# Reordering the last five macros of a graph attention layer, and splitting the last segment sums by columns

### What is the reference?

```python
hf = nfeat @ W_fc
el, er = per-head dots of hf with attn_l and attn_r
e = leaky_relu(el[src] + er[dst], 0.2)
m = segment_max(e, dst)
ex = exp(e - m[dst])
denom = segment_sum(ex, dst)
gat = segment_sum(ex / denom[dst] * h[src], dst) + bias
out = gat + hf / (indeg + 1)
h_e = segment_sum(efeat @ W_e + b_e, dst) / max(indeg, 1)
result = layernorm(x + out + h_e)
```

### What does the change do?

The loop now covers macros 1 to 46, and macros 47 to 51 are written out. In them each engine has its own order:

- TensorE: `to_edges(u)` comes ahead of the loads of the bank numbers (except for the last macro). In macro 47 nothing is turned for macro 49 afterwards; from macro 48 on `turn_el(u + 1)` stands behind `to_edges(u)`, where it stood at the end of the slot before. `maxima_to_nodes(u + 1)` stands between the halves of `sums(u)` (in macro 50 `turn_runs` stands between the first quarter and the second), where it stood ahead of all of them.
- ScalarE: the weights of macro u come ahead of both copies of the turned one-hots of macro u + 1.
- VectorE: the node numbers are loaded ahead of the maxima, the ring addresses after the exponents; the exponents of u are no longer interleaved with the run parts of u + 1, which stand between the halves of the products (macros 48, 49) or behind them (macro 50).
- Last macro: both banks are cleared, the 129 columns of edge features and the one are summed for all 16 columns (`edge_sums`), then the 136 columns of products and weights (`node_sums`).

```diff
-        LOOPS = (NM - 4) // RING
+        LOOPS = (NM - 6) // RING
+        LAST = LOOPS * RING + 1
...
+            def edge_sums(m, r, round_m, banks):
 
                 pe.wait_ge(ef_loaded[r], round_m)
                 pe.wait_ge(onehots_widened, m + 1)
+                pe.wait_ge(sums_added, m * MC + 1)
+                with pe.If(banks[MC] < 1):
+                    for bank_ in ps_main:
+                        nc.tensor.matmul(bank_[:, 0:ROW], zeros_b[:, 0:P], zeros_b[:, 0:ROW], start=True, stop=False,
+                                         skip_group_check=True)
+                    for c in range(MC):
+                        o = ps_main[0][:, 0:HF] if c == 0 else ps_pair[:, bass.ds(banks[c] * BANK, HF)]
+                        nc.tensor.matmul(o, S[:, r, c, :], rows[:, r, c, 0:HF], start=False, stop=True, skip_group_check=True)
+
+            def node_sums(m, r, banks):
+
                 pe.wait_ge(weight_columns_ready, m + 1)
                 with pe.If(banks[MC] < 1):
                     for c in range(MC):
                         if c % QC == 0:
                             pe.wait_ge(products_ready, m * MC + (c + QC))
...
+                        o = ps_main[0][:, HF:ROW] if c == 0 else ps_pair[:, bass.ds(banks[c] * BANK + HF, ROW - HF)]
+                        nc.tensor.matmul(o, S[:, r, c, :], rows[:, r, c, HF:ROW], start=False, stop=True,
                                          skip_group_check=True).then_inc(columns_summed, 1)
...
+            u, v = LAST, LAST + 1
+            to_edges(u)
+            banks = bank_values(u)
+            turn_runs(v)
+            turn_S(v, v % RING)
+            maxima_to_nodes(v, v % RING)
+            sums(u, u % RING, (u // RING + 1) * G16, banks)
+            for u in range(LAST + 1, NM - 2):
+                v = u + 1
+                to_edges(u)
+                banks = bank_values(u)
+                turn_el(v, v % RING)
+                turn_S(v, v % RING)
+                turn_runs(v)
+                sums(u, u % RING, (u // RING + 1) * G16, banks, slice(0, MC // 2))
+                maxima_to_nodes(v, v % RING)
+                sums(u, u % RING, (u // RING + 1) * G16, banks, slice(MC // 2, MC))
+            u, v = NM - 2, NM - 1
+            to_edges(u)
+            banks = bank_values(u)
+            turn_S(v, v % RING)
+            turn_el(v, v % RING)
+            sums(u, u % RING, (u // RING + 1) * G16, banks, slice(0, QC))
+            turn_runs(v)
+            sums(u, u % RING, (u // RING + 1) * G16, banks, slice(QC, 2 * QC))
+            maxima_to_nodes(v, v % RING)
+            sums(u, u % RING, (u // RING + 1) * G16, banks, slice(2 * QC, MC))
+            banks = bank_values(v)
+            to_edges(v)
+            edge_sums(v, v % RING, (v // RING + 1) * G16, banks)
+            node_sums(v, v % RING, banks)
...
+            for u in range(LAST + 1, NM - 1):
+                v = u + 1
+                stage_er(u)
+                take_el(v, v % RING)
+                act.wait_ge(fac_exponent_ready, u + 1)
+                nc.scalar.activation(fac[:, :], fd[:, :], ACT.Exp).then_inc(fac_ready, 1)
+                place_starts(v)
+                weights(u, u % RING)
+                place_ST(v, 0)
+                place_ST(v, 1)
+                masks(v)
+                if v < NM - 1:
+                    starts(v + 1)
+                widen(v, v % RING)
...
+            slot(LAST, LAST % RING, True)
+            for u in range(LAST + 1, NM):
+                soft = Chain(dve, soft_steps, u * SOFT)
+                ks, k0 = node_maxima(u, soft, True, columns(ENG.DVE, ktab, u - 1, MC + 1, KD))
+                add_in(u - 1, ks)
+                exponents_at(u, u % RING, soft)
+                exponents_sloped(soft)
+                exponents_below(soft)
+                exponents_clipped(soft)
+                gs = columns(ENG.DVE, gtab, u, MC, GMAX)
+                if u < NM - 2:
+                    rescale(u, soft, k0, True)
+                    run_maxima(u + 1)
+                    products(u, u % RING, gs, slice(0, MC // 2))
+                    run_parts(u + 1)
+                    products(u, u % RING, gs, slice(MC // 2, MC))
+                else:
+                    rescale(u, soft, k0, True)
+                    products(u, u % RING, gs)
+                    if u < NM - 1:
+                        run_maxima(u + 1)
+                        run_parts(u + 1)
```

More of the change, by code:

```diff
@@ L355, in columns @@
                 skip_runtime_bounds_check_because="the tables are counts that end at the shapes' numbers of tiles")[1]
-        LOOPS = (NM - 4) // RING
+        LOOPS = (NM - 6) // RING
+        LAST = LOOPS * RING + 1
+        assert LAST == NM - 5
         def raw_rows(c, a, n, words):
@@ L590, in bank_values @@
                 return columns(ENG.PE, btab, m, MC + 1, 1, MC + 1)
-            def sums(m, r, round_m, banks):
+            def edge_sums(m, r, round_m, banks):
                 pe.wait_ge(ef_loaded[r], round_m)
                 pe.wait_ge(onehots_widened, m + 1)
-                pe.wait_ge(weight_columns_ready, m + 1)
                 pe.wait_ge(sums_added, m * MC + 1)
                 with pe.If(banks[MC] < 1):
+                    for bank_ in ps_main:
+                        nc.tensor.matmul(bank_[:, 0:ROW], zeros_b[:, 0:P], zeros_b[:, 0:ROW], start=True, stop=False,
+                                         skip_group_check=True)
@@ L599, in sums @@
                     for c in range(MC):
+                        o = ps_main[0][:, 0:HF] if c == 0 else ps_pair[:, bass.ds(banks[c] * BANK, HF)]
+                        nc.tensor.matmul(o, S[:, r, c, :], rows[:, r, c, 0:HF], start=False, stop=True, skip_group_check=True)
+            def node_sums(m, r, banks):
+                pe.wait_ge(weight_columns_ready, m + 1)
+                with pe.If(banks[MC] < 1):
+                    for c in range(MC):
+                        if c % QC == 0:
+                            pe.wait_ge(products_ready, m * MC + (c + QC))
+                        o = ps_main[0][:, HF:ROW] if c == 0 else ps_pair[:, bass.ds(banks[c] * BANK + HF, ROW - HF)]
+                        nc.tensor.matmul(o, S[:, r, c, :], rows[:, r, c, HF:ROW], start=False, stop=True,
+                                         skip_group_check=True).then_inc(columns_summed, 1)
+                with pe.Else():
+                    for c in range(MC):
+                        if c % QC == 0:
+                            pe.wait_ge(products_ready, m * MC + (c + QC))
+                        if c > 0:
+                            pe.wait_ge(sums_added, m * MC + (c + 1))
+                        nc.tensor.matmul(ps_main[0][:, 0:ROW], S[:, r, c, :], rows[:, r, c, 0:ROW],
+                                         start=True, stop=True, skip_group_check=True).then_inc(columns_summed, 1)
@@ L600, in sums @@
+            def sums(m, r, round_m, banks, part=slice(0, MC)):
+                if part.start == 0:
+                    pe.wait_ge(ef_loaded[r], round_m)
+                    pe.wait_ge(onehots_widened, m + 1)
+                    pe.wait_ge(weight_columns_ready, m + 1)
+                    pe.wait_ge(sums_added, m * MC + 1)
+                with pe.If(banks[MC] < 1):
+                    for c in range(MC)[part]:
                         if c % QC == 0:
@@ L610, in sums @@
                                          skip_group_check=True).then_inc(columns_summed, 1)
[L611 to L618, removed]
+                if part.stop == MC:
+                    with pe.Else():
+                        for c in range(MC):
+                            if c % QC == 0:
+                                pe.wait_ge(products_ready, m * MC + (c + QC))
+                            if c > 0:
+                                pe.wait_ge(sums_added, m * MC + (c + 1))
+                            nc.tensor.matmul(ps_main[0][:, 0:ROW], S[:, r, c, :], rows[:, r, c, 0:ROW],
+                                             start=True, stop=True, skip_group_check=True).then_inc(columns_summed, 1)
             def turn_el(m, r):
@@ L677, in _ @@
                     slot(i * RING + (1 + j), (1 + j) % RING, j, i * G16 + (1 + (1 + j) // RING) * G16, True, True)
-            for u in range(LOOPS * RING + 1, NM):
-                slot(u, u % RING, (u + 1) % RING, (u // RING + 1) * G16, u + 1 < NM, u + 2 < NM)
+            u, v = LAST, LAST + 1
[29 more added lines that the diff above has]
+            node_sums(v, v % RING, banks)
             def turn_means(b):
@@ L853, in _ @@
                     slot(i * RING + (1 + j), (1 + j) % RING, j, True, True)
-            for u in range(LOOPS * RING + 1, NM):
-                slot(u, u % RING, (u + 1) % RING, u + 1 < NM, u + 2 < NM)
+            slot(LAST, LAST % RING, (LAST + 1) % RING, True, True)
+            for u in range(LAST + 1, NM - 1):
[12 more added lines that the diff above has]
+                widen(v, v % RING)
```

(77 more changed lines are left out.)

### Where does the old version spend its time?

The page is one execution under the profiler, slowest core; times in us unless marked ns, Lnnn a source line. Parts: engine busy times, 40 slices in busy tenths (PEclk is TensorE's granted clock), DMA queues, the critical chain, the costliest instruction groups (busy, mean ns, idle before and its releaser), DMA issues.

```text
span 1098.6 us, 32436 instructions
## 1 busy us (share of the span) xinstructions
PE 811.7 (74%) x8160; PEld 676.4 (62%) x8162; DVE 707.6 (64%) x2555; ACT 525.3 (48%) x2368; POOL 758.9 (69%) x806
## 2 busy tenths in 40 slices
PE   5665867867777857877786869688688777686896
PEld 5654756656665646666665657566566656575753
DVE  4685765756755746756665757566666657575876
ACT  3753534545534534544444435444445445453377
POOL 6777777777777777777777777777777777774000
PEclk9967886967867876877777787868878788786899
DMA  8554443534444443534444444434444444443912
GB/s 206 149 137 118 106 125 94 133 96 106 123 104 122 126 102 96 129 99 109 117 112 116 105 124 101 127 94 123 104 112 117 110 119 104 122 104 87 248 37 85
DMA packets 179533, 127.73 MB, mean 116 GB/s; under 512 B 27700, under 2 KB 166754, under 8 KB 179378
## 3 DMA queue, kind: packets, MB, share of 16 engines
q1 hardware_dynamic: 150962, 69.88, 22.7%
q0 software_dynamic: 25248, 54.90, 21.6%
q10 hardware_dynamic: 3168, 1.57, 0.5%
HBM read 119.64 MB, written 6.60 MB: 115 GB/s over the span
## 4 chain that ended last, share of the span: by engine, by line
POOL 49%; issue 32%; PE 6%; ACT 4%; DVE 4%; POOLq 3%; DMA 1%; DVEq 1%; ACTq 0%; SPq 0%
POOL G L481 48%; POOLq L504 3%; PE ps_pair L609 3%; DVE rows L1173 1%; PE ps_t L586 1%; ACT acc L885 1%; ACT ST L779 1%; POOL rows L492 1%; ACT el_now L792 1%; PE ps_st L637 1%; DMA G<-node_table,srcT 0%; DMA S<-src 0%; ACT ps_x L866 0%; DVE halves L1236 0%; ACT Sb L875 0%
## 5 line engine op out<-in xcount | busy, mean ns | idle before, releaser
L481 POOL DMA_INDIRECT G<-node_table,srcT x766 | 729.2, 952 | 233.7 <-issue 230.6
L609 PE MATMUL ps_pair<-rows,S 128*128 128x265 f32 x1664 | 464.6, 446 | 0.0
L609 PEld LDWEIGHTS ps_pair<-rows,S 128*128 128x128 f32 x1664 | 372.2, 227 | 80.2
L779 ACT ACTIVATE ST<-ps_st 128x1024 bf16<-128x1024 bf16 x104 | 105.8, 1018 | 279.7 <-PE ps_st L637 269.7
L586 PE MATMUL ps_t<-nodes,ST 128*128 128x16 bf16 x2496 | 80.5, 190 | 161.1 <-issue 159.9
L792 ACT ACTIVATE el_now<-G 128x8 f32 x832 | 94.2, 201 | 187.9 <-POOLq L474 172.0
L1173 DVE TENSOR_TENSOR rows<-G,ps_e 128x128 f32<-128x128 f32 x832 | 169.3, 282 | 22.2 <-ACT ps_e L815 21.2
L586 PEld LDWEIGHTS ps_t<-nodes,ST 128*128 128x128 bf16 x2496 | 75.8, 103 | 170.8 <-issue 170.8
L1033 DVE TENSOR_TENSOR Sb<-ps_e,dlocT 128x2048 bf16<-128x2048 f32 x52 | 118.8, 2284 | 0.2 <-ACT ps_e L771 0.2
L1141 DVE TENSOR_TENSOR zz<-el_now,ps_t 128x128 f32<-128x128 f32 x52 | 14.8, 285 | 139.3 <-PE ps_t L586 109.2
L786 ACT ACTIVATE nodes<-er_parts 128x24 f32 x832 | 99.5, 232 | 0.0
(11 more groups left out here) (264 smaller groups left out, 809.0 us busy)
## 6 DMA issues: line engine op xcount, KB each, us to landing
rows<-edge_attr SPq DMA_DIRECT2D x832, 64.0 KB
G<-node_table,srcT POOLq DMA_INDIRECT x766
node_table<-acc SPq DMA_DIRECT2D x12, 272.0 KB
out<-acc SPq DMA_DIRECT2D x6, 448.0 KB
G<-x SPq DMA_DIRECT2D x4, 448.0 KB, 6.4
G<-node_table SPq DMA_DIRECT2D x4, 448.0 KB, 6.6
acc<-x ACTq DMA_DIRECT2D x6, 256.0 KB, 7.0
acc<-x SPq DMA_DIRECT2D x6, 256.0 KB, 8.6
```

Of the source, the lines that this page charges most:

```text
L481: nc.gpsimd.indirect_dma_start(out=place, out_offset=None, in_=table, in_offset=bass.IndirectOffsetOnAxis(ap=srcT[:, t:t + 1], axis=0)).th ...
L609: nc.tensor.matmul(o, S[:, r, c, :], rows[:, r, c, 0:ROW], start=c == 0, stop=True, skip_group_check=True).then_inc(columns_summed, 1)
L779: nc.scalar.activation(ST[:, h * (MC // 2):(h + 1) * (MC // 2), :].rearrange("p c n -> p (c n)"), ps_st[h][:, :].bitcast(BF16), ACT.Copy). ...
```

### How long did it take before?

| What | Before |
|---|---|
| median of 3 runs | 1098.19 us |
| the profiled execution: its time, its span | 1100.4 us, 1098.6 us |
| busy shares: PE, DVE, ACT, POOL | 74%, 64%, 48%, 69% |
| chain that ended last: POOL, issue, PE, ACT, DVE | 49%, 32%, 6%, 4%, 4% |
| last gather issued by POOL | ends at 1005.0 us of the span |
| sums of macro 49, 50, 51 on PE (32 instructions each) | 10.08, 7.33, 9.99 us long |
| granted clock 985 to 1005, 1005 to 1016, 1016 to 1033, 1033 to 1044 us | 0.74, 0.70, 0.97, 0.74 |
| epilogue after the last sums | 1043.4 to 1098.6 us |

### What happened to the run time?

About level: a run takes 0.27% less time than it did.

The kernel after takes 1095.96 us (median of 11 runs, 1093.71 to 1097.95), the kernel before 1099.17 us beside it (11 runs, 1097.73 to 1101.88): ratio 0.9973, 95% interval 0.9964 to 0.9981. That is 3.2 us less by the medians and 3.0 us (0.27%) by the ratio.

The account below looks back on a forecast made before the run. GpSimd's gathers pace the kernel until about 1005 us, so only the tail shrinks: 4 to 4.5 us from earlier products plus 2 to 2.5 us from split sums, together about 7, less 1, giving 1092.0 us (range 1087.5 to 1096.5).

Parts of the forecast that it names:

- the split sums: Last macro: edge columns summed ahead of the products, two passes of 4.6 to 6 us each, gaining 2 to 2.5 us more.
- Where the time can be gained: Only from the last gather, 1004.04 us, to the end of the last sums, 1043.4 us; the 55 us epilogue moves with it.
- The start of the tail: Macro 49: to_edges near 991 us instead of 1000.63 us, products about 997.5 us, sums near 998.5 us, some 7 us earlier.
- products of 50 near 1012.5: Macro 50 in the tail: sums of 49 end and to_edges of 50 runs near 1009 us, products start near 1012.5 us.
- The rest of the way to macro 51: Maxima of 51 near 1019.5 us, to_edges near 1025, products near 1028 against 1032.29 us: 4 to 4.5 us earlier.
- The allowance for newly written-out code: Slow starts of the newly written-out code in the tail: 1 us taken off the predicted gain.
- the order: New engine orders in macros 49 to 51: products of 51 start 4 to 4.5 us earlier.

### Why was the prediction right in direction and forecast about twice the gain?

The prediction was 1092.0 us from 1098.19 us, 6.2 us less (0.56%). Measured was 1095.96 us beside 1099.17 us, 3.2 us less by the medians and 0.27% (0.19 to 0.36) by the ratio: about half. The measured time lies in the stated range of 1087.5 to 1096.5 us, near its upper end; that it does is in part luck, as two errors of opposite sign met.

**The main cause of the measured outcome.** The gain is that of the split sums: with the split alone the kernel took 1095.93 us (ratio 0.9958). The new orders alone made it slower, 1101.06 us (ratio 1.0013). In macro 50 they lay open a register load of TensorE that takes 4.05 us and had been hidden behind matrix work, and they put it ahead of `turn_el` of macro 51, for which ScalarE waits before it takes the weights of 50. With that load moved back the whole change took 1093.88 us (ratio 0.9952), and with all such loads cut to 1.37 us by padding their table 1091.31 us (ratio 0.9917).

- **Where the time can be gained.** The prediction sought the whole gain in the tail from the last gather to the last sums, with the epilogue moving along. In the traces of the two kernels this held: the last gather is issued at 1004.04 and 1003.69 us, the tail went from 39.4 to 37.2 us, and 55.2 us follow in both. It does not hold for a much shorter tail: with the padded table the tail was 29.5 us and 58.2 us followed, as VectorE has two batches of the epilogue ahead of the addition of the last sums.
- **The start of the tail.** `to_edges` of macro 49 was said to run near 991 us and its products near 997.5 us: measured 990.54 and 997.28 us. Right.
- **The step that failed: "products of 50 near 1012.5".** They started at 1016.82 us. The prediction had read the 3.99 us of idle time ahead of `to_edges` in macro 49 as a cost that the new order removes. It is a load whose length does not depend on its place, and the question for each of the three written-out macros was what would run beside it at its new place. For 49 it is the wait for the gathers, and the move is free. For 50 no wait for gathers is left, the array is empty behind `to_edges`, and 3.66 us stand open. With the load moved back in macro 50 alone the kernel took 1093.88 us, 2.1 us less than the whole change.
- **What carried the delay to the products.** In both kernels ScalarE places the starts of macro 51 ahead of the weights of 50. Before, TensorE had turned what the starts need ahead of the load and `to_edges` of 50, and they were placed 3.4 us before the weights were due. After the change `turn_el` of 51 stands behind the load and the turning of 16 one-hots, so the exponents, ready at 1011.4 us, waited until 1016.33 us. With weights and starts swapped on ScalarE the kernel took 1093.53 us. The prediction followed each engine's work and passed over this wait between two of them.
- **The rest of the way to macro 51.** Two more loads moved into the open: 1.33 us ahead of `to_edges` of 51 on TensorE (behind a last part of the sums only 3.83 us long, where 7.33 us had hidden it) and 1.14 us on VectorE, whose ring addresses are now loaded behind the exponents. These two are read from the trace, not tried by themselves. The products of 51 started at 1034.64 us, 2.35 us later than before, where 4 to 4.5 us earlier was predicted.
- **The split was mis-sized, on the low side.** Predicted 2 to 2.5 us, measured 3.5 us by the medians and 4.6 us by the ratio with the split alone. The price of a narrow matmul instruction was taken too high: 0.145 us, from the epilogue, where 3.73 us for 32 instructions of 129 columns and 3.88 us for 32 of 136 columns at full clock make 0.12 us. The passes took 5.38 and 3.88 us where 4.6 to 6 us each was said. With the split alone the last sums ended 8.0 us behind the start of the products, where one pass had ended 11.1 us behind it; the prediction's figures give 8.5 us.
- **The allowance for newly written-out code.** 1 us was taken off for it. The one long gap behind `to_edges` of macro 50 was the load, and it shrank to 0.86 us with the table padded. What is left of instruction fetching was not measured.

The two errors had opposite signs: about 6 us too much for the order, 1 to 2.5 us too little for the split. With the loads short in both kernels, the whole change gave 5.7 to 6.2 us, close to the 6.2 us forecast; the trace with the padded table had a granted clock of 1.00 from 1005 to 1033 us, which the prediction did not count on, and what that adds was not separated.

### What carries over to other kernels?

Before an instruction is moved into a waiting time, look up its length in the trace, queue instructions included, and check at each new place that something waits or works beside it for so long; a place that is free in one macro is not free in the next. Column groups of a sum that don't depend on the last operand can be summed ahead of it: here that ended the sums 3.1 us earlier, although both passes together cost slightly more than one. Lay tables for register loads so that every row starts at a multiple of 16 bytes from the first. When a tail has become shorter, look again at what the other engines have in their program ahead of its last step.

### What did the runs show of the hardware?

- **A register load of 17 words on TensorE takes 4.03 to 4.08 us or 1.37 us, by where its row starts.** With rows 68 bytes apart every fourth macro's load was short (but for the very first, 1.56 us), those whose row lies a multiple of 16 bytes behind the first. With rows 80 bytes apart 51 of 52 took 1.35 to 1.38 us and the first 1.57 us. VectorE's loads from rows at multiples of 64 bytes took 1.37 us for 17 words and 1.11 us for 16. The numbers fit one access of 0.27 us for each 16 bytes (5 of them 1.37 us, 4 of them 1.11 us) and, where the row is not aligned, one of 0.24 us for each word (17 of them 4.04 us); this is an estimate worked out from these times, and other lengths were not tried.
- The Trainium skill, "Advanced Engine Details and Errata", section Memory Cachelines, says that SBUF has lines of 16 bytes; the step at multiples of 16 bytes agrees with it. The Trainium skill, "Runtime: NRT & Kernel Launch", section Instruction fetch mechanics, puts a register load at about 200 ns a register, and the page speaks of loads from HBM. The table here lies in SBUF; its unaligned loads come to 0.24 us a register and agree roughly, while the aligned ones come to 0.08 us.
- **TensorE's queue runs ahead of its array, and a register load then overlaps matrix work**: the load of macro 50, moved back ahead of `to_edges`, began 1.1 us after the start of 3.83 us of sums. Behind `to_edges` of macro 50, with nothing queued before it, 3.66 of its 4.05 us stood open.
- **The pass of 129 columns took 5.38 us where the stretch from 1031 to 1037 us was granted 0.72 of the clock, and 3.73 us in the kernel with the padded table, at a granted clock of 1.00.** A float32 pass of 265 columns took 7.33 us at full clock, and two passes of 129 and 136 columns 3.73 + 3.88 = 7.61 us: halving the columns cost 0.3 us in all, although every one-hot is loaded twice.
